# A graph network on one core: eight one-hots of cells in flight instead of four while the edge counts are built

## The chip, the cores and the metric

The kernel runs on one core of a Trainium2 chip. The time is the device time of one execution in microseconds. The profile shows the engines TensorE (PE, its weight loads as PEld), VectorE (DVE), ScalarE (ACT), GpSimd (POOL), and SyncE (SP), which issues most of the transfers.

## The reference, cut to what matters

There are 3125 nodes of 256 features and 50000 edges, sorted by destination. Four graph layers follow each other, each added to its input and layer-normalised:

```python
edge_index = jnp.stack([src, dst])
x = _layernorm(x + _L0_gnn_ref(x, edge_index, W, b))           # normalised sum over neighbours
x = _layernorm(x + _L1_gnn_ref(x, src, dst, Wq, bq, ...))      # attention over the edges, 4 heads, gate
x = _layernorm(x + _L2_gnn_ref(x, edge_index, weight, attn_l, attn_r))
x = _layernorm(x + _L3_gnn_ref(x, W1, b1, W2, b2, edge_index)) # mean over neighbours
```

The first and the last need, for each node, the sum of its neighbours' rows, `segment_sum(x[src], dst)`. The kernel does not gather rows for these two. It builds the table of counts (how many edges go from node s to node d) once and multiplies it with the features.

## The kernel before, in words

**The build of the counts.** The destinations are cut into 200 windows of 16 nodes (`WIN`). For a window, the counts are a table of 25 x 16 = 400 cells (`CELLS`) on each of 128 partitions: partition and cell together name a pair of source and destination. A table takes one of the eight PSUM banks. The edges are laid out in 600 items (`NI`) of 128 edges, each item for one window. For an item i, VectorE makes two one-hots: a cell one-hot (L1392, 128 edges x 400 cells, bf16) and a place one-hot (L1380, 128 edges x 128 partitions), which is made for eight items at once. TensorE multiplies them into the bank of the window (L998); a matmul adds 128 edges to the counts.

The loop is written out for 75 groups of eight items. VectorE makes one place one-hot of eight, then eight cell one-hots. The place one-hots have four buffers of eight in `mask` (`at_place`); the cell one-hots have four buffers in `maskT` (`cells`). A cell one-hot is one tensor_scalar on VectorE and signals `cell_hot`; it waits on `built`, which every matmul raises, until the matmul that read its buffer four items before is done (L1390). `built` is raised once before the loop by the matmuls that open the banks (L985), hence the wait for `i - 2`.

TensorE's queue for a group: load eight registers with the banks of the eight items (L990), wait for the place one-hot, load the number of the last item's window into a register and wait until ScalarE has emptied that window's bank (L993), and then for each item wait for its cell one-hot (L996) and multiply (L998). The engine's instruction queue runs through these in order, so a register load stands ahead of each burst of eight matmuls.

ScalarE takes each finished window: it loads from `done_at` after which matmul the window is complete (L767), copies the bank to a strip in `aux` (L769), and multiplies the bank by zero (L771), which raises `emptied`. Eight windows are a strip of 1.6 MB; SyncE stores 23 of the 25 strips to `counts_t` (L489), with two strip buffers in turn.

**Behind the build.** VectorE goes on alone at once with the weights of the skip gate, L1395 to L1402, where L1397 writes `prod`, the first 1024 words of `pairs`; then it finds where runs of equal destinations begin (L1405 to L1407), makes the ends (L1412) that TensorE spreads with two matmuls (L880), and works out the gates (L1419 to L1428). Only then does it transpose the strips' counts (L1490), which SyncE stores. TensorE starts the first layer's sums with the strips (L1036) when ScalarE has emptied the last bank; its part of `spread_ends` stands behind sixteen products of the first strip (32 records). Later stages are attention over the edges, the third layer and the last layer's sums (L1144). `pairs` also holds `win_of` and `bank_of`, from word 848 on, which the register loads of the build read; from then on it holds the attention loop's products and destination rows.

Of the kernel before, what the change touches and what calls it, by code (L numbers as in the profile page):

```python
# [6 lines left out]
BF16 = mybir.dt.bfloat16  # L7
# [31 lines left out]
CELLS = USED * WIN  # L39
IP, IC = 120, 5  # L40
NI = IP * IC
# [44 lines left out]
def gnn_kernel(nc, x, edges, edges_t, w_all, w_l2, bias, attn, wgate, scalars, out):  # L86
# [15 lines left out]
    with ctx:  # L102
        def sb(name, shape, dt=F32):
            return ctx.enter_context(nc.sbuf_tensor(name, shape, dt))

        def sem(name):
            return ctx.enter_context(nc.semaphore(name))
# [36 lines left out]
        columns = arena[:, bias_at + 9 * D:bias_at + 9 * D + 2 * NI].rearrange("p (s i) -> p s i", s=2)  # L144
        mask = sb("mask", [P, 2, GRP, P])
        maskT = sb("maskT", [P, GRP, P])
        pairs = sb("pairs", [P, 2 * GRP * P])
# [60 lines left out]
        def within(tensor, at, shape, dt=F32):  # L208

            words = 1  # L210
            for n in shape[1:]:
                words *= n
            names = "tabc"[:len(tensor.shape) - 1]
            flat = tensor[:].rearrange(f"p {' '.join(names)} -> p ({' '.join(names)})") if len(names) > 1 else tensor[:]
            flat = flat[0:shape[0], at:at + words]
            flat = flat if dt == F32 else flat.bitcast(dt)
            names = "xyz"[:len(shape) - 1]
            sizes = dict(zip(names, shape[1:]))
            sizes.pop(names[0])
            return flat.rearrange(f"p ({' '.join(names)}) -> p {' '.join(names)}", **sizes) if len(names) > 1 else flat  # L220
# [36 lines left out]
        first_row, last_row, items, start, off, doff = (within(aux, 5992 + n * NT, [P, NT]) for n in range(6))  # L257
# [19 lines left out]
        below = within(acc[1], 5408, [P, P // WIN - 1, P])  # L277
        win_of = within(pairs, 848, [P, NI], I32)
        bank_of = within(pairs, 848 + NI, [P, NI], I32)
        cells = maskT[:].rearrange("p g e -> p (g e)").bitcast(BF16)[:, 0:4 * CELLS].rearrange(  # L280
            "p (s c) -> p s c", s=4)
        cell_row = iota_w[:].bitcast(F16)
        done_at = stage_xT[0:1, 0:WINS].bitcast(I32)
        turned_counts = [within(mask, 0, [P, USED, SQ]), within(mask, 4 * GRP * P // 4, [P, USED, SQ]),
# [6 lines left out]
        zero_b = within(ring, 2 * NW + P // 2, [P, P // 2]).bitcast(BF16)  # L291
# [22 lines left out]
        ps = ctx.enter_context(nc.psum_tensor("ps", [P, 8, 512], F32))  # L314
# [57 lines left out]
        tables_ready, emptied, built = sem("tables_ready"), sem("emptied"), sem("built")  # L372
# [28 lines left out]
        def strip_of(j):  # L401
            return early_strips[1 - j] if j < 2 else late_strips[j % 2]
# [462 lines left out]
        def _(pe):  # L865
# [51 lines left out]
            def counts(first, last):  # L917
                def step(p):
                    for group in range(first, last + 1):
# [5 lines left out]
                      skip_group_check=True).then_inc(deg_full, 1)  # L925
# [4 lines left out]
            for n in range(P // WIN - 1):  # L930
                mm = pe.matmul(ps[:, 5, n * NT:(n + 1) * NT], below[:, n, :], deg[:], start=True, stop=True)
# [4 lines left out]
                      stop=True).then_inc(cum_ready, 1)  # L936
# [21 lines left out]
            for g in range(IC):  # L958
                mm = pe.matmul(ps[:, 6 + g // 4, g % 4 * IP:(g % 4 + 1) * IP], ones[0:IP, :], win_diag[:, g, :],
                               start=True, stop=True)  # L960
            mm.then_inc(wins_full, 1)
            pe.wait_ge(diag_ready, 1)
            for g in range(4):
                mm = pe.matmul(ps[:, 5, g * WG:(g + 1) * WG], ones[0:WG, :], tile_diag[:, g, :],
                               start=True, stop=True)
# [16 lines left out]
            pe.wait_ge(tables_ready, 1)  # L982
            pe.wait_ge(block_out, NB)
            for n in range(BANKS):
                mm = pe.matmul(ps[:, n, 0:CELLS], zero_b, cells[:, 0, :], start=True, stop=False, skip_group_check=True)  # L985
            mm.then_inc(built, 1)
            pe.sem_inc(emptied, BANKS)
            bank_regs = [pe.alloc_register(f"bank{j}") for j in range(GRP)]
            for g in range(NI // GRP):
                pe.load(bank_regs, bank_of[0:1, g * GRP:(g + 1) * GRP])  # L990
                pe.wait_ge(low_hot, g + 1)
                last = (g + 1) * GRP
                pe.wait_ge(emptied, pe.value_load(win_of[0:1, last - 1:last], min_val=1, max_val=WINS))  # L993
                for j in range(GRP):
                    i = g * GRP + j
                    pe.wait_ge(cell_hot, i + 1)  # L996
                    bank = pe.snap(bank_regs[j], min_val=0, max_val=BANKS - 1)
                    pe.matmul(ps[:, bass.ds(bank, 1), 0:CELLS].rearrange("p a b -> p (a b)"), at_place[:, g % 4, j, :],  # L998
                              cells[:, i % 4, :], start=False, stop=False, skip_group_check=True).then_inc(built, 1)

            def turn_tile(x_tile):
                pe.wait_ge(staged, QKVS * NT + x_tile + 1)
# [23 lines left out]
            for k in range(NT + 2):  # L1026
# [5 lines left out]
                for n in range(QPT):  # L1032
                    if j is not None:
                        at, count = PARTS[n]
                        for h in range(at, at + count):
                            mm = pe.matmul(ps[:, k % 2, 0:D], strip_of(j)[:, h, :], acc[0][:, h, 0:D],  # L1036
                                           start=h == 0, stop=h == USED - 1)
# [4 lines left out]
                    elif k == 1 and n == 0:  # L1042
                        pe.matmul(ps[:, k % 2, 0:D], ident[:], acc[0][:, TILES[k], 0:D], start=True,
                                  stop=True).then_inc(neighbours, 1)
# [43 lines left out]
            for s in range(NQ + QPB + 1):  # L1088
# [11 lines left out]
                if ends_a_block:  # L1100
                    pe.wait_ge(ends_made, b + 1)
                    pe.matmul(ps[:, 6, P:P + 2 * BLK], same_head[:], placed.rearrange("p s w -> p (s w)"),
                              start=True, stop=True).then_inc(ends_over, 1)
# [7 lines left out]
                if ends_a_block:  # L1111
# [4 lines left out]
                    if b > 0:  # L1116
                        pe.wait_ge(factor_in, b)
                        pe.matmul(ps[:, 6, 3 * P:3 * P + H], ones[:], sel_f, start=True,
                                  stop=True).then_inc(factor_over, 1)
# [19 lines left out]
            for h in range(USED):  # L1139
# [3 lines left out]
                for t in range(USED):  # L1143
                    mm = pe.matmul(ps[:, 6 + h % 2, 0:SW], node_cols[h % 3][:, t * P:(t + 1) * P], acc[0][:, t, 0:SW],  # L1144
                                   start=t == 0, stop=t == USED - 1)
# [3 lines left out]
        def _(v):  # L1149
            chain = [0]  # L1150

            def link(ins):

                chain[0] += 1
                ins.then_inc(dve_seq, 1)
                v.wait_ge(dve_seq, chain[0])

            def bias(n, count=1):
                return bias_bc[:, n * D:(n + count) * D]
# [212 lines left out]
                               dstl[:, 0:NW].unsqueeze(2).to_broadcast([P, NW, H])))  # L1372
            v.sem_inc(keys_ready, 1)

            v.memset(cells[:, 0, :], 0.0).then_inc(tables_ready, 1)

            def make_low_hot(g):

                shape3 = [P, GRP, P]
                v.tensor_tensor(at_place[:, g % 4, :, :], iota_b.unsqueeze(1).to_broadcast(shape3),  # L1380
                                columns[:, 0, g * GRP:(g + 1) * GRP].unsqueeze(2).to_broadcast(shape3),
                                ALU.is_equal).then_inc(low_hot, 1)

            v.wait_ge(built, 1)
            for g in range(NI // GRP):
                if g >= 4:
                    v.wait_ge(built, (g - 3) * GRP + 1)
                make_low_hot(g)
                for i in range(g * GRP, (g + 1) * GRP):
                    if i >= 4:  # L1390
                        v.wait_ge(built, i - 2)
                    v.tensor_scalar(cells[:, i % 4, :], cell_row, columns[:, 1, i:i + 1], None,  # L1392
                                    ALU.is_equal).then_inc(cell_hot, 1)

            link(v.tensor_tensor(wgate_bc[:, 0:D], wgate_bc[:, 0:D], wgate_bc[:, 2 * D:3 * D], ALU.add))  # L1395
            for n, row in enumerate((w_sb[:, 0, 4 * D:5 * D], w_sb[:, 1, 4 * D:5 * D], bias(4))):
                link(v.tensor_tensor(prod[:, 0, 0:D], row, wgate_bc[:, 0:D], ALU.mult))  # L1397
# [440 lines left out]
```

## Time and profile before

| | us |
|---|---|
| median of 3 runs | 2091.45 |
| lowest and highest | 2087.73, 2092.34 |
| profiled execution, its own time | 2085.04 |
| its span, first to last instruction | 2083.5 |
| busy in it: PE, DVE, ACT, POOL | 1524.3, 1307.7, 798.5, 540.7 |
| build of the counts, first to last burst of L998 | 187.86 to 478.71 |

The page's own forty slices show how the engines share the span; each digit is the busy share of a slice of 52 us in tenths, PEclk the granted TensorE clock in tenths of full speed:

```profile
PE   5844655667999999868778777788702505899998
DVE  7566888886444434358999999999777407311111
ACT  1222556552011101105677776677737505300000
PEclk8566677679999999967999999989956857999999
```

The build is the fourth to ninth slice.

### The profile page before, as it was taken

What the parts mean: (1) busy time and instruction counts of PE and PEld (TensorE: products, weight loads), DVE (VectorE), ACT (ScalarE), POOL (GpSimd) and SP (SyncE); (2) the same over time, 40 slices, a digit from 0 to 9 for tenths busy, and PEclk for the clock granted to TensorE, in tenths of its full rate; (3) what the DMA queues carried; (4) which work ended last, traced back from release to release, by engine and by line L of the source; (5) the groups of instructions that cost most, each with busy time, mean ns of one, the idle gap of its engine ahead of it and who ended that gap; (6) DMA issues with size and microseconds to landing.
All of it is one profiled execution on the core that took longest, in us unless ns stands there. A gap on an engine that the chain in (4) does not pass through costs nothing.

```text
span 2083.5 us, 26623 instructions
## 1 busy us (share of the span) xinstructions
PE 1524.3 (73%) x6327; PEld 1097.2 (53%) x6327; DVE 1307.7 (63%) x3141; ACT 798.5 (38%) x2714; POOL 540.7 (26%) x582
## 2 busy tenths in 40 slices
PE   5844655667999999868778777788702505899998
PEld 3632222225777777635556555556401304788887
DVE  7566888886444434358999999999777407311111
ACT  1222556552011101105677776677737505300000
POOL 0010000000000000057777777777103372100000
PEclk8566677679999999967999999989956857999999
DMA  4001333333566766568787777877340220698894
GB/s 161 0 14 42 134 151 126 158 126 126 214 238 249 270 240 233 187 201 252 246 240 234 241 237 241 238 232 236 119 130 11 65 54 6 127 181 163 162 170 79
DMA packets 201572, 340.19 MB, mean 163 GB/s; under 512 B 33489, under 2 KB 137179, under 8 KB 195291
## 3 DMA queue, kind: packets, MB, share of 16 engines
q1 hardware_dynamic: 165739, 225.23, 36.3%
q0 software_dynamic: 35712, 113.55, 18.1%
q8 instruction: 51, 0.84, 0.2%
q14 instruction: 70, 0.57, 0.1%
HBM read 236.31 MB, written 99.66 MB: 161 GB/s over the span
## 4 chain that ended last, share of the span: by engine, by line
PE 48%; DVE 27%; issue 15%; ACT 4%; DVEq 3%; POOL 1%; DMA 1%; ACTq 1%; SPq 0%; POOLq 0%
PE ps L1144 13%; PE ps L1036 12%; DVE maskT L1392 6%; PE ps L1072 5%; DVE acc L1566 4%; DVE mask L1380 3%; PE ps L1083 3%; PE ps L1015 2%; PE ps L998 2%; PE ps L1019 2%; DVE pairs L1542 2%; ACT arena L829 2%; DVE maskT L1521 1%; PE ps L912 1%; POOL arena L679 1%
## 5 line engine op out<-in xcount | busy, mean ns | idle before, releaser
L679 POOL DMA_INDIRECT arena<-vq_table,srcT x416 | 420.9, 1012 | 165.7 <-issue 98.6
L829 ACT ACTIVATE arena<-arena 128x64 f32<-128x64 f32 x1664 | 398.5, 334 | 0.4
L1072 PE MATMUL ps<-aux,maskT 128*128 x832 | 253.6, 434 | 54.1 <-DVE maskT L1521 47.7
L1083 PE MATMUL ps<-arena,mask 128*128 128x260 f32 x832 | 254.4, 421 | 30.5 <-DVE acc L1566 18.5
L1144 PE MATMUL ps<-acc,arena 128*128 128x257 f32 x1250 | 271.1, 380 | 0.5 <-DVEq L1777 0.5
L998 PE MATMUL ps<-maskT,mask 128*128 128x400 bf16 x600 | 176.7, 434 | 118.2 <-DVE maskT L1392 90.8
L1036 PE MATMUL ps<-acc,arena 128*128 128x256 f32 x1150 | 259.7, 379 | 0.0
L1144 PEld LDWEIGHTS ps<-acc,arena 128*128 128x128 f32 x1250 | 237.4, 190 | 34.2 <-DVEq L1777 0.9
L1036 PEld LDWEIGHTS ps<-acc,arena 128*128 128x128 f32 x1150 | 216.7, 190 | 48.6 <-issue 22.5
L1072 PEld LDWEIGHTS ps<-aux,maskT 128*128 128x128 f32 x832 | 169.0, 214 | 120.1 <-issue 96.8
L1083 PEld LDWEIGHTS ps<-arena,mask 128*128 128x128 f32 x832 | 158.4, 204 | 86.9 <-ACT arena L829 44.5
L1392 DVE TENSOR_SCALAR maskT<-iota_w,arena 128x400 bf16<-128x400 f16 x600 | 162.2, 319 | 53.3 <-PE ps L998 52.2
L668 POOL COPY arena<-stage_xT 128x256 f32<-128x256 f32 x26 | 10.4, 402 | 712.3 <-ACT stage_xT L795 711.2
L998 PEld LDWEIGHTS ps<-maskT,mask 128*128 128x128 bf16 x600 | 63.5, 106 | 231.9 <-issue 206.9
L1566 DVE TENSOR_TENSOR acc<-acc,ps 128x260 f32 x416 | 172.1, 414 | 20.8 <-PE ps L1083 15.7
L903 PE MATMUL ps<-ident,stage_xT 128*128 128x128 f32 x78 | 24.7, 330 | 197.9 <-issue 166.6
L1542 DVE TENSOR_TENSOR pairs<-ps,arena 128x512 f32<-128x512 f32 x208 | 141.7, 681 | 16.4 <-DMA arena<-vq_table,srcT 15.9
L769 ACT COPY aux<-ps 128x400 f32<-128x400 f32 x200 | 98.8, 494 | 124.9 <-PE ps L998 118.5
L1783 DVE TENSOR_SCALAR rcnt<-ps 128x1 f32<-128x1 f32 x25 | 3.9, 158 | 219.5 <-PE ps L1144 219.5
L1551 DVE TENSOR_REDUCE arena<-pairs 128x8 f32<-128x512 f32 x208 | 140.7, 677 | 0.6
L903 PEld LDWEIGHTS ps<-ident,stage_xT 128*128 128x128 f32 x78 | 12.0, 154 | 206.6 <-issue 176.5
L862 ACT ACTIVATE sd<-mv,eps_col 128x1 f32<-128x1 f32 x25 | 7.4, 295 | 266.2 <-DVE mv L1791 266.2
(331 smaller groups left out, 1941.0 us busy)
## 6 DMA issues: line engine op xcount, KB each, us to landing
arena<-counts SPq DMA_DIRECT2D x96, 400.0 KB, 7.2
counts_t<-aux SPq DMA_DIRECT2D x23, 1600.0 KB, 5.2
arena<-counts_t SPq DMA_DIRECT2D x23, 1600.0 KB, 7.4
pairs<-dst_rows SPq DMA_DIRECT2D x104, 256.0 KB, 4.7
counts<-mask SPq DMA_DIRECT2D x50, 400.0 KB, 5.1
counts<-maskT SPq DMA_DIRECT2D x25, 400.0 KB, 5.3
counts<-pairs SPq DMA_DIRECT2D x25, 400.0 KB, 5.4
vq_table<-arena SPq DMA_DIRECT2D x26, 256.0 KB, 2.0
```

Of the source, the lines that this page charges most:

```text
L679: pool.indirect_dma_start(out=slots[:, i % SLOTS, :], out_offset=None, in_=vq_table, in_offset=bass.IndirectOffsetOnAxis(ap=srcT[:, i:i + ...
L769: nc.scalar.copy(early_strips[(t + 1) % 2][:, :, n * WIN:(n + 1) * WIN], bank.rearrange("p (h d) -> p h d", d=WIN))
L829: ins = nc.scalar.mul(rows, rows, slots[:, i % SLOTS, D + h:D + h + 1])
L998: pe.matmul(ps[:, bass.ds(bank, 1), 0:CELLS].rearrange("p a b -> p (a b)"), at_place[:, g % 4, j, :], cells[:, i % 4, :], start=False, sto ...
L1036: mm = pe.matmul(ps[:, k % 2, 0:D], strip_of(j)[:, h, :], acc[0][:, h, 0:D], start=h == 0, stop=h == USED - 1)
L1072: mm = pe.matmul(ps[:, q % 3, n * D:(n + 1) * D], maskT[:, s % 2 * QUAD + q % 2 * 2 + n, :], aux[:, bass.ds(tiles[q % 4 * 2 + n], 1), :].r ...
L1083: pe.matmul(ps[:, 3 + i % 3, 0:D + H], mask[:, i // GRP % 2, i % GRP, :], slots[:, i % SLOTS, 0:D + H], start=True, stop=True).then_inc(v_ ...
L1144: mm = pe.matmul(ps[:, 6 + h % 2, 0:SW], node_cols[h % 3][:, t * P:(t + 1) * P], acc[0][:, t, 0:SW], start=t == 0, stop=t == USED - 1)
L1392: v.tensor_scalar(cells[:, i % 4, :], cell_row, columns[:, 1, i:i + 1], None, ALU.is_equal).then_inc(cell_hot, 1)
L1542: v.tensor_tensor(prod[:, q % 2, :].rearrange("p (a b) -> p a b", a=2), ps[:, q % 3, :].rearrange("p (a b) -> p a b", a=2), slots[:, i % S ...
L1551: v.tensor_reduce(score[:, b % 2, at:at + 2, :].rearrange("p w h -> p (w h)"), prod[:, q % 2, :].rearrange("p (g d) -> p g d", d=HD), X_AX ...
L1566: v.tensor_tensor(into, into, ps[:, 3 + i % 3, 0:D + H], ALU.add).then_inc(v_added, 1)
```

## The change

The cell one-hots get eight buffers: four in `maskT` as before and four in the first 800 words of `pairs`. A cell one-hot waits for the matmul eight items before, and the matmul reads buffer `i % 8`. Since `prod` lies over the new buffers, VectorE waits for all matmuls of the build ahead of L1395.

```diff
-        cells = maskT[:].rearrange("p g e -> p (g e)").bitcast(BF16)[:, 0:4 * CELLS].rearrange(
-            "p (s c) -> p s c", s=4)
+        cells = [flat.bitcast(BF16)[:, 0:4 * CELLS].rearrange("p (s c) -> p s c", s=4)[:, n, :]
+                 for flat in (maskT[:].rearrange("p g e -> p (g e)"), pairs[:, 0:2 * CELLS]) for n in range(4)]
...
-                mm = pe.matmul(ps[:, n, 0:CELLS], zero_b, cells[:, 0, :], start=True, stop=False, skip_group_check=True)
+                mm = pe.matmul(ps[:, n, 0:CELLS], zero_b, cells[0], start=True, stop=False, skip_group_check=True)
...
-                              cells[:, i % 4, :], start=False, stop=False, skip_group_check=True).then_inc(built, 1)
+                              cells[i % 8], start=False, stop=False, skip_group_check=True).then_inc(built, 1)
...
-            v.memset(cells[:, 0, :], 0.0).then_inc(tables_ready, 1)
+            v.memset(cells[0], 0.0).then_inc(tables_ready, 1)
...
                 make_low_hot(g)
                 for i in range(g * GRP, (g + 1) * GRP):
-                    if i >= 4:
-                        v.wait_ge(built, i - 2)
-                    v.tensor_scalar(cells[:, i % 4, :], cell_row, columns[:, 1, i:i + 1], None,
+                    if i >= 8:
+                        v.wait_ge(built, i - 6)
+                    v.tensor_scalar(cells[i % 8], cell_row, columns[:, 1, i:i + 1], None,
                                     ALU.is_equal).then_inc(cell_hot, 1)
 
+            v.wait_ge(built, NI + 1)
             link(v.tensor_tensor(wgate_bc[:, 0:D], wgate_bc[:, 0:D], wgate_bc[:, 2 * D:3 * D], ALU.add))
```

## Rows read from the trace of the kernel before

**Rows 1.** The page's chain that ended last: shares of the span by line.

```profile
PE ps L1144 13%; PE ps L1036 12%; DVE maskT L1392 6%; PE ps L1072 5%; DVE acc L1566 4%; DVE mask L1380 3%; PE ps L1083 3%; PE ps L1015 2%; PE ps L998 2%; PE ps L1019 2%; DVE pairs L1542 2%; ACT arena L829 2%; DVE maskT L1521 1%; PE ps L912 1%; POOL arena L679 1%
```

**Rows 2.** The page's costliest groups: busy us, mean ns | idle us before, its releaser.

```profile
L998 PE MATMUL ps<-maskT,mask 128*128 128x400 bf16 x600 | 176.7, 434 | 118.2 <-DVE maskT L1392 90.8
...
L1392 DVE TENSOR_SCALAR maskT<-iota_w,arena 128x400 bf16<-128x400 f16 x600 | 162.2, 319 | 53.3 <-PE ps L998 52.2
...
L769 ACT COPY aux<-ps 128x400 f32<-128x400 f32 x200 | 98.8, 494 | 124.9 <-PE ps L998 118.5
```

**Rows 3.** Busy us by engine in the stretch of the build; then clock, DMA share, GB/s.

```profile
187.86:478.71 290.85, 174.80 (x593) 62.70 (x593) 237.95 (x667) 172.80 (x398) 0.00 (x0) 0.74 0.31 130
```

**Rows 4.** Timeline from 300 us (start, length, engine, line): bursts at 1.2 GHz.

```profile
302.32 2.85 PE L998 MATMUL ps<-maskT,mask 128*128 128x400 bf16 x8 [1.37 <-DVE maskT L1392]
302.88 1.32 DVE L1392 TENSOR_SCALAR maskT<-iota_w,arena 128x400 bf16<-128x400 f16 x4 [0.52 <-PE ps L998]
...
304.12 1.22 DVE L1380 TENSOR_TENSOR mask<-arena 128x1024 bf16<-128x1024 bf16 x1
...
306.24 2.85 PE L998 MATMUL ps<-maskT,mask 128*128 128x400 bf16 x8 [1.07 <-DVE maskT L1392]
...
310.96 1.51 PE L998 MATMUL ps<-maskT,mask 128*128 128x400 bf16 x4 [1.88 <-DVE maskT L1392]
```

**Rows 5.** Timeline from 254 us: one spacing of bursts at 2.4 GHz.

```profile
256.41 1.89 PE L998 MATMUL ps<-maskT,mask 128*128 128x400 bf16 x8 [1.07 <-DVE maskT L1392]
256.79 1.02 DVE L1392 TENSOR_SCALAR maskT<-iota_w,arena 128x400 bf16<-128x400 f16 x4 [0.35 <-PE ps L998]
...
257.72 1.22 DVE L1380 TENSOR_TENSOR mask<-arena 128x1024 bf16<-128x1024 bf16 x1
...
258.86 1.02 DVE L1392 TENSOR_SCALAR maskT<-iota_w,arena 128x400 bf16<-128x400 f16 x4
...
259.84 0.34 PE L998 MATMUL ps<-maskT,mask 128*128 128x400 bf16 x1 [1.54 <-DVE maskT L1392]
```

**Rows 6.** Chain of waits at 223 us: four matmuls whose cells stand ready, 2.4 GHz.

```profile
222.94 0.85 PE ps L998 x4
```

**Rows 7.** TensorE's timeline from 254 us: bursts behind a long register load.

```profile
264.29 1.89 PE L998 MATMUL ps<-maskT,mask 128*128 128x400 bf16 x8 [2.56 <-DVE maskT L1392]
...
275.46 2.26 PE L998 MATMUL ps<-maskT,mask 128*128 128x400 bf16 x8 [2.40 <-ACT ps L771]
...
282.84 2.85 PE L998 MATMUL ps<-maskT,mask 128*128 128x400 bf16 x8 [1.07 <-ACT ps L771]
287.25 2.85 PE L998 MATMUL ps<-maskT,mask 128*128 128x400 bf16 x8 [1.56 <-DVE maskT L1392]
```

**Rows 8.** Register loads, L990 (ns: least, median, most), all, then one; a weight load.

```profile
L990 PEldq TENSOR_LOAD <-pairs x75: 587/592/1828, 183.1 to 476.8; - x75
...
L990 PEldq TENSOR_LOAD <-pairs x1: 1718/1718/1718, 308.3 to 308.3; - x1
...
308.25 0.11 PEld L998 LDWEIGHTS ps<-maskT,mask 128*128 128x128 bf16 x1 [0.23 <-issue]
```

**Rows 9.** The stores of strips, their landing, and ScalarE's register loads.

```profile
L489 SPq DMA_DIRECT2D counts_t<-aux x23: 319/319/331, 198.3 to 459.0; - x23
...
DMA to landing us min/median/max: 5.2/5.2/5.9
...
L767 ACTq TENSOR_LOAD <-stage_xT x200: 271/281/901, 182.5 to 477.4; - x100
```

**Rows 10.** Timeline from 478 us: the end of the build and what starts behind it.

```profile
478.71 1.89 PE L998 MATMUL ps<-maskT,mask 128*128 128x400 bf16 x8 [1.55 <-DVE maskT L1392]
...
480.02 0.42 DVE L1395 TENSOR_TENSOR wgate_bc<-wgate_bc 128x256 f32<-128x256 f32 x1
...
481.57 7.17 PE L1036 MATMUL ps<-acc,aux 128*128 128x256 f32 x32 [0.98 <-ACT ps L771]
...
490.02 1.66 PE L880 MATMUL ps<-arena,same_head 128*128 128x416 f32 x4 [1.27 <-DVE arena L1412]
```

## The prediction

> **What bounds the kernel now.** I read the profile from the outside in. The page's chain of waits comes first: TensorE has 48% of it, yet VectorE's lines 1392 and 1380, the makers of the one-hots, hold 6% and 3% of the span in it, and line 998, the build's matmul, another 2% [rows 1]. So the build of the counts is paced between two engines. The costliest groups say the same from both sides: the 600 matmuls of L998 were kept idle 118.2 us, 90.8 of it put down to L1392, and L1392 was kept idle 53.3 us by L998 [rows 2]. ScalarE, which empties the windows, waited 118.5 us for L998 and is no bound. Next, the stretches: from the first burst of eight matmuls (187.86) to the last (478.71) there are 290.85 us for 74 spacings. TensorE is busy 174.8 of them and VectorE 238.0, at a mean granted clock of 0.74, so about half of the time is at 1.2 GHz and half at 2.4 [rows 3].
>
> Then one spacing at each clock, instruction by instruction. At 1.2 GHz [rows 4] a burst starts at 302.32; cell 4 of the next bundle of eight waits for its first matmul and starts at 302.88 (0.56 later); cells 4 to 7 follow at the matmuls' pace and the place one-hot of the group after starts at 304.12 (1.24); it takes 1.22, to 305.34; the next burst starts at 306.24 (0.90). Sum 3.92. At 2.4 GHz [rows 5]: 256.41, 256.79 (0.38), 257.72 (0.93), 258.94 (1.22), 259.84 (0.90). Sum 3.43. Every part is a link of one closed loop: matmul 0 releases cell 4, cells 4 to 7 hold up the place one-hot, and TensorE can't read the number of the window nor start before it has that one-hot. Neither engine is full: it is the buffer of four that closes the loop.
>
> The 74 spacings fall into four kinds, by TensorE's clock and by whether the load of eight bank registers ahead of the burst was a short or a long one. I sorted the bursts by the start of each; the first of each kind that the rows show is named.
> - 1.2 GHz, short load: 23 of them, 90.3 us in all, mean 3.92 [rows 4].
> - 2.4 GHz, short load: 28, 96.6 us, mean 3.45 [rows 5].
> - 2.4 GHz, long load: 12, 52.5 us, mean 4.38 (259.84 to 264.29 is 4.45) [rows 5, 7].
> - 1.2 GHz, long load: 11, 51.5 us, mean 4.68 (282.84 to 287.25 is 4.41) [rows 7].
>
> The load has a median of 592 ns and a largest of 1828 [rows 8]. There are 23 long ones (1.41 to 1.83 us), and 23 stores of strips [rows 9]: each store is followed by exactly one, beginning 1.9 to 3.4 us after its issue. The store lands after 5.2 us; ScalarE's own register loads go from 281 to as much as 901 ns in the same stretches [rows 9]. I take it as a cost of the transfer beside it, which the change leaves.
>
> **The change part by part.** *The wait of a cell moves from four matmuls back to eight.* The loop above opens: cells 4 to 7 of a group wait for matmuls 4 to 7 of the group before, long done. What each engine needs of its own is late next.
>
> VectorE alone: four cells from start to start take 257.72 - 256.79 = 0.93, the place one-hot holds the next cell off by 258.86 - 257.72 = 1.14 [rows 5]. 2 x 0.93 + 1.14 = 3.00 us per group.
>
> TensorE alone at 1.2 GHz: in the burst of 306.24 the last weight load starts at 308.25 and the register load right behind it at 308.3, 2.04 after the burst's start [rows 8]. A short one takes 0.59; the window's load and what stands between it and the burst take 0.9 (the next burst is at 310.96, and the long load begun at 308.3 took 1.718) [rows 4, 8]; 0.90 is also what lies between the end of a place one-hot and its burst where that is the last to come, for the same reason. The sum is 2.04 + 0.59 + 0.90 = 3.53.
>
> TensorE alone at 2.4 GHz: with its cells ready, matmuls start (0.85 - 0.34) / 3 = 0.17 apart [rows 6], half the 0.333 of the slow bursts ((2.85 - 0.54) / 7 = 0.33) [rows 4]. The eighth would start at 7 x 0.17 = 1.19 and the register load about 0.1 ahead of it, at 1.09; now, with cells 4 to 7 made to order, it comes at 1.57. Then 1.09 + 0.59 + 0.90 = 2.58, under VectorE's 3.00, so VectorE bounds these groups.
>
> The terms:
> - 23 at 1.2 GHz, short load: 3.92 - 3.53 = 0.39 each, 9.0 us.
> - 28 at 2.4 GHz, short load: 3.45 - 3.00 = 0.45 each, 12.6 us.
> - 12 at 2.4 GHz, long load: the load begins 1.57 - 1.09 = 0.48 sooner, 5.8 us.
> - 11 at 1.2 GHz, long load: already TensorE's own chain (2.04 + 1.72 + 0.90 = 4.66 against a mean of 4.68). Nothing.
> - While a long load holds TensorE, VectorE now runs on until eight cells stand ready, and the two groups behind go at TensorE's 2.58 and not at 3.00. That is at most 12 x 2 x 0.42 = 10.1 us, at least nothing where the clock has dropped meanwhile. I take 7, nearer the upper end, because a store comes only every third group and so both groups usually lie before the next.
>
> *The new wait for all of the build's matmuls ahead of line 1395.* It is needed because `prod` lies where cells 4 to 7 now are. VectorE went on at 480.02, while the last burst ended at 478.71 + 1.89 = 480.60 [rows 10]. Everything behind it on VectorE is the path: the skip gate, the row starts, the ends for the spread matmul (490.02) [rows 10], then the first transposes of counts and their stores. It costs 0.6 us, whole. Bounds: nothing if VectorE is the later one anyway (its last cell ends then just ahead of the burst's end), and 2.85 + 0.04 = 2.9 us if a whole slow burst is still to come [rows 4].
>
> *Two further loops on these buffers.* The place one-hots wait for four groups back as before, and TensorE's wait for emptied banks reaches eight windows, three groups, back. ScalarE takes 494 + 501 ns a window (the pair of L769 and L771; the first in rows 2), 2.65 us for the 200 / 75 = 2.67 windows of a group, and a little more beside a store. That is below 3.00, so I charge nothing; with it as the bound of a 2.4 GHz group I would still be at 3.0. The change of the cells' address and the matmul's operand cost nothing I can find a reason for: same shapes, same strides, another buffer. A twentieth of 0.23 us per cell either way would be 600 x 0.012 = 7 us; I take nothing, and keep it in the range.
>
> Sum: 9.0 + 12.6 + 5.8 + 7 - 0.6 = 33.8, say 34 us. Behind the build everything hangs on VectorE's chain and on transfers issued behind it, and no start in it is held by an earlier job still under way: TensorE had waited 1.27 us for the ends at 490.02 [rows 10]. So the gain shifts the rest as a whole. The profiled execution took 2085.04 us (span 2083.5 and 1.5 around it) and would take 2051; it is 6.4 us under the median of the runs, 2091.45, so the median comes to 2057.5.
>
> **The clock.** The split between the kinds is the largest unknown. The burst at 275.46 took 2.26 us, between the 1.89 of a fast and the 2.85 of a slow one: the clock fell within it, and TensorE had idled 2.40 us behind a long load before. Behind 2.56 us of idling, at 264.29, it did not fall [rows 7]. With long gaps now 0.3 to 0.5 us shorter at 2.4 GHz and the others down from 1.54 to about 1.1, I expect a little more time at 2.4 GHz, if anything. By the terms above the 34 slow groups would take (23 x 3.53 + 11 x 4.68) / 34 = 3.90 each and the fast ones about 3.05, so a group that changes its level is worth 0.85 us, and ten of them 8.5.
>
> The Trainium skill ("TensorE: Matmul & The Clock Gate", Part 1, "What's actually happening") puts it so: "the default state is throttled, and activity releases the throttle." The idling ahead of the falls agrees with it; taken to its end it would give the first rival below, 2026, and the forecast if the gaps behind the stores go on resetting the clock.
>
> **The rivals.**
> *The denser build stays at 2.4 GHz.* Shorter gaps keep TensorE awake, and all 74 spacings are VectorE's 3.00, with long loads mostly absorbed: 74 x 3.05 = 226 against 290.8. Gain 65, time 2026. For it: the last bursts, behind the last store, all lie at 2.4 GHz already (the 1.89 us burst at 478.71) [rows 10]. Against: the gaps behind a long load are still over 2 us.
> *The clock lies low, or long loads come twice per store.* All at 1.2 GHz: 51 x 3.53 + 23 x 4.66 = 287, gain 3, time 2088. Or: bursts now come every 3.0 to 3.5 us and a store lands in 5.2, so a second load may fall into it: 23 x 1.2 = 28 us given back, gain 6, time 2085. Against the second: a long load itself puts the next one 1.8 + 0.9 + 1.1 = 3.8 us on, and the latest of the 23 long ones began 3.4 us after its store's issue. Either in part gives about 2078.
> *Slower.* The new wait turns against the kernel if the build ends at 1.2 GHz: then its price is 2.9 us, and the first strip's 32 matmul records ahead of the spread matmul take twice their 7.17 us, 7 us more, of which 1.3 is free [rows 10]. That is 8.6 us late. It decides once the build gains less than that, which needs it at 1.2 GHz nearly throughout (gain 3): 2097.
> *The change doesn't do what it says:* VectorE doesn't get ahead since something else of the loop stays, as the banks or the place one-hots; the 0.6 us remain and the time is 2092. The counts of the waits speak against it (i - 6 is matmul i - 8).
>
> **How the numbers follow.** The forecast, 2057.5, has a chance of 0.66, with 2047 to 2068 as its own range; all at 2.4 GHz 0.12; low clock or doubled long loads 0.15 (a third of it within the limit of no change); slower 0.03; no effect 0.04. A measurement of this kernel tells 0.2%, about 4 us, from no change. The first two and two thirds of the third are faster: 0.88. Same: 0.05 + 0.04 = 0.09. Slower: 0.03. The range goes up to 2076, most of the partial third case, and down to 2036, where some 25 of the 34 slow groups have gone over to 2.4 GHz beside the sum.
>
> **What would show it.** In the changed kernel's profile VectorE's idle ahead of L1392 (53 us) falls below 20 where the cells wait no more; bursts come 3.0 us apart at 2.4 GHz and 3.5 at 1.2, and the spacings with a long load at 1.2 GHz stay at 4.7; the first strip's stage begins 34 us sooner and everything behind it by as much; a wait of VectorE for L998 ahead of L1395 of about 0.6 us appears. I am wrong if the mean clock of the build leaves 0.65 to 0.85, if there are more than 23 long loads, or if the stages behind the build take up or give back over 5 us.

## The result, and the profile after

The changed kernel takes 2024.20 us in the median of four runs (2022.76 to 2025.99), against 2089.59 us for the kernel before in the runs beside it. The ratio is 0.9687, with a 95% interval of 0.967 to 0.9704. The gain is 65 us where I had forecast 34, and the time lies 12 us under my range. In the profiled executions the span went from 2083.5 to 2022.5 us, 61.0 less; that of before lay 4.6 us under its runs' median, hence the difference to 65.

The page's chain by line, and two of its costliest groups (busy us, mean ns | idle us before, its releaser), to set beside [rows 1] and [rows 2]:

```profile
PE ps L1144 13%; PE ps L1036 12%; PE ps L1072 5%; DVE mask L1380 4%; DVE acc L1567 4%; DVE pairs L1392 4%; DVE maskT L1392 4%; PE ps L1083 3%; PE ps L1015 3%; PE ps L1019 2%; DVE maskT L1522 2%; ACT arena L829 2%; DVE pairs L1543 1%; PE ps L912 1%; POOL arena L679 1%
...
L998 PE MATMUL ps<-maskT,mask 128*128 128x400 bf16 x300 | 76.0, 384 | 98.3 <-DVE pairs L1392 76.0
...
L769 ACT COPY aux<-ps 128x400 f32<-128x400 f32 x200 | 99.2, 496 | 65.9 <-PE ps L998 60.3
```

L998 has left the chain's list; of the build only VectorE's lines are in it, with 12% of a shorter span. The matmuls are now two groups of 300, by the buffer that they read. ScalarE waits 60 us for them, half of what it did.

The gain is where it was forecast, and nowhere else. The stretch from the first burst to the last is 229.16 us (290.85 before, [rows 3]), 61.7 less. What lies outside this stretch took 1792.7 us before and takes 1793.3. The view of the stretch, with busy time of PE, PEld, DVE, ACT and POOL, then the mean granted clock, the DMA share and GB/s:

```profile
187.68:416.84 229.16, 133.12 (x592) 62.90 (x593) 227.81 (x667) 169.33 (x397) 0.00 (x0) 0.90 0.40 166
```

Two numbers stand out. VectorE is busy 227.8 of 229.2 us; it hardly ever stands idle. And the mean clock is 0.90, not 0.74: by the clock's records 47 us of the stretch lay at 1.2 GHz, against 153 us before. The second number looks like the explanation of the miss. It is not, as the experiments show.

L1392's instructions (ns: least, median, most) and what they waited for, to set beside the 53.3 us of [rows 2]:

```profile
L1392 DVE TENSOR_SCALAR maskT<-iota_w,arena x300: 311/316/325, 186.6 to 416.6; 128x400 bf16<-128x400 f16 x150
L1392 DVE TENSOR_SCALAR pairs<-iota_w,arena x300: 311/316/325, 187.6 to 417.5; 128x400 bf16<-128x400 f16 x150
...
  PE ps L998: 0.7, 3
...
  PE ps L998: 89.0, 53
```

The idle time that the view puts down to the matmuls is 0.7 us in all, and a cell one-hot costs the same in `pairs` as in `maskT`. VectorE's timeline around 258 us, the same kind of stretch as [rows 5]:

```profile
255.33 1.22 DVE L1380 TENSOR_TENSOR mask<-arena 128x1024 bf16<-128x1024 bf16 x1
256.74 1.02 DVE L1392 TENSOR_SCALAR maskT<-iota_w,arena 128x400 bf16<-128x400 f16 x4 [0.19 <-PE ps L998]
257.68 1.02 DVE L1392 TENSOR_SCALAR pairs<-iota_w,arena 128x400 bf16<-128x400 f16 x4
258.61 1.22 DVE L1380 TENSOR_TENSOR mask<-arena 128x1024 bf16<-128x1024 bf16 x1
...
261.61 1.22 DVE L1380 TENSOR_TENSOR mask<-arena 128x1024 bf16<-128x1024 bf16 x1
```

From 258.61 to 261.61 it is the 3.00 us that I had worked out for VectorE alone; 63 of its 74 steps are 3.0. The other eleven take 3.15 to 4.10 us and hold 7.0 us more than 3.00 each. One of them:

```profile
302.45 1.22 DVE L1380 TENSOR_TENSOR mask<-arena 128x1024 bf16<-128x1024 bf16 x1
303.66 1.32 DVE L1392 TENSOR_SCALAR maskT<-iota_w,arena 128x400 bf16<-128x400 f16 x4
305.00 1.32 DVE L1392 TENSOR_SCALAR pairs<-iota_w,arena 128x400 bf16<-128x400 f16 x4
306.24 1.22 DVE L1380 TENSOR_TENSOR mask<-arena 128x1024 bf16<-128x1024 bf16 x1
```

Four cells take 1.32 us here and not 1.02: they start 0.33 us apart, the spacing of the matmuls at 1.2 GHz, because the eight buffers are full and each cell waits for a matmul. VectorE counts as busy all the same, since a cell one-hot lasts 0.32 us. So neither the busy time nor the 0.7 us of idle time shows the size of these 7.0 us; the steps do.

The 0.19 us ahead of 256.74 is the buffer of eight running full too, behind a long register load, whose burst TensorE's timeline shows at 256.36:

```profile
256.36 0.85 PE L998 MATMUL ps<-maskT,mask 128*128 128x400 bf16 x4 [2.74 <-DVE pairs L1392]
...
258.83 0.85 PE L998 MATMUL ps<-maskT,mask 128*128 128x400 bf16 x4 [0.95 <-DVE pairs L1392]
...
261.33 0.85 PE L998 MATMUL ps<-maskT,mask 128*128 128x400 bf16 x4 [0.97 <-DVE pairs L1392]
```

After a long load TensorE catches up at 2.47 and 2.50 us a group (I had 2.58). The view puts the idle time down to L1392, whose cells had been there for over a microsecond; what the burst waited for are the two register loads, which the view doesn't count.

Now the place where the prediction failed, a burst at 1.2 GHz. TensorE's timeline:

```profile
303.12 1.51 PE L998 MATMUL ps<-maskT,mask 128*128 128x400 bf16 x4 [2.96 <-DVE pairs L1392]
304.42 1.54 PE L998 MATMUL ps<-pairs,mask 128*128 128x400 bf16 x4
305.75 1.17 PE L998 MATMUL ps<-maskT,mask 128*128 128x400 bf16 x4
```

and the two register loads of the next group in it (ns, start in us), L990 and L993:

```profile
L990 PEldq TENSOR_LOAD <-pairs x1: 593/593/593, 304.1 to 304.1; - x1
...
L993 PEldq TENSOR_LOAD <-pairs x1: 302/302/302, 304.8 to 304.8; - x1
```

The burst starts at 303.12 and the next at 305.75, 2.64 later by the unrounded starts, with no idle time between them. The load of bank registers begins at 304.1, 1.0 us after the burst's start, when four of its eight matmuls haven't started. In [rows 8] it came 2.04 us after it.

The new wait ahead of the skip gate (the line is L1396 now) is there, at the price forecast:

```profile
418.40 0.42 DVE L1396 TENSOR_TENSOR wgate_bc<-wgate_bc 128x256 f32<-128x256 f32 x1 [0.60 <-PE ps L998]
```

### The profile page after: what moved, and what is told of

It reads as the page before. It is cut to its first block, busy times and chain, and to the rows that moved or that the text cites. A ratio compares the mean times of both kernels' runs of the same rounds, so it can differ in the third digit from the quotient of the medians.

```text
span 2022.5 us, 26623 instructions
## 1 busy us (share of the span) xinstructions
PE 1486.6 (74%) x6327; PEld 1102.1 (54%) x6327; DVE 1295.8 (64%) x3141; ACT 795.3 (39%) x2714; POOL 537.6 (27%) x582
## 4 chain that ended last, share of the span: by engine, by line
PE 47%; DVE 29%; issue 14%; ACT 4%; DVEq 3%; POOL 2%; DMA 1%; ACTq 1%; SPq 0%; POOLq 0%
PE ps L1144 13%; PE ps L1036 12%; PE ps L1072 5%; DVE mask L1380 4%; DVE acc L1567 4%; DVE pairs L1392 4%; DVE maskT L1392 4%; PE ps L1083 3%; PE ps L1015 3%; PE ps L1019 2%; DVE maskT L1522 2%; ACT arena L829 2%; DVE pairs L1543 1%; PE ps L912 1%; POOL arena L679 1%
## 5 line engine op out<-in xcount | busy, mean ns | idle before, releaser
L1072 PE MATMUL ps<-aux,maskT 128*128 x832 | 245.4, 422 | 53.9 <-DVE maskT L1522 47.4
L1072 PEld LDWEIGHTS ps<-aux,maskT 128*128 128x128 f32 x832 | 162.7, 207 | 118.9 <-issue 97.9
L1083 PEld LDWEIGHTS ps<-arena,mask 128*128 128x128 f32 x832 | 163.8, 209 | 85.9 <-ACT arena L829 41.6
L998 PE MATMUL ps<-maskT,mask 128*128 128x400 bf16 x300 | 76.0, 384 | 98.3 <-DVE pairs L1392 76.0
L998 PEld LDWEIGHTS ps<-maskT,mask 128*128 128x128 bf16 x300 | 31.2, 104 | 142.4 <-issue 133.6
L771 ACT ACTIVATE ps<-ps 128x400 f32<-128x400 f32 x200 | 100.7, 504 | 0.0
```

Source lines behind the costliest of these rows:

```text
L771: nc.scalar.mul(bank, bank, 0.0).then_inc(emptied, 1)
L1072: mm = pe.matmul(ps[:, q % 3, n * D:(n + 1) * D], maskT[:, s % 2 * QUAD + q % 2 * 2 + n, :], aux[:, bass.ds(tiles[q % 4 * 2 + n], 1), :].r ...
L1083: pe.matmul(ps[:, 3 + i % 3, 0:D + H], mask[:, i // GRP % 2, i % GRP, :], slots[:, i % SLOTS, 0:D + H], start=True, stop=True).then_inc(v_ ...
```

## The experiments

Two theories stood against each other. *The loop:* with its cells ready, TensorE's sequencer runs ahead of its matmuls, so its own need per group is about 2.5 to 2.7 us at either clock, and VectorE's 3.00 bounds every group. *The clock:* the step for 1.2 GHz was right, and the gain beyond the forecast came because the denser bursts held the clock at 2.4 GHz.

### The buffers without the wait

```diff
-                    if i >= 8:
-                        v.wait_ge(built, i - 6)
+                    if i >= 4:
+                        v.wait_ge(built, i - 2)
```

> Eight buffers, four of them in pairs, and the new wait ahead of L1395, but a cell still waits for the matmul four items back. If the gain comes from opening the loop alone: 2090, the kernel before and 0.6 us of the new wait; VectorE idle ahead of L1392 some 52 us, clock of the build 0.74. If writing the cells to another place has a share in it, the time is below 2085.

Measured: 2087.12 us against 2088.31 beside it, ratio 1.000 (0.999 to 1.0009). The stretch of the build:

```profile
187.22:479.67 292.45, 178.23 (x593) 63.12 (x593) 238.96 (x667) 173.60 (x398) 0.00 (x0) 0.71 0.31 130
```

Where the one-hots lie is worth nothing either way. All of the gain hangs on how far back the wait reaches. The 0.6 us are too small for this comparison.

### Five, six and seven in flight

The same line, with `i >= 5` and `built, i - 3`, then `i >= 6` and `i - 4`, then `i >= 7` and `i - 5`.

> A cell waits for the matmul five items back. Theory of the loop: three cells and not four lie in it, so it takes 0.38 + 3 x 0.233 + 1.22 + 0.90 = 3.20 us at 2.4 GHz and 3.58 at 1.2; groups with a long load 4.3. 23 x 4.3 + 51 x 3.4 = 272 us for the build, 2067 in all. Theory of the clock (the gain beyond the forecast came because the clock stays up): no middle value, the time near that of one of the two kernels, and low with the clock at 0.9, high with it at 0.75.

> Six items back. Theory of the loop: 0.38 + 2 x 0.233 + 1.22 + 0.90 = 2.97 at 2.4 GHz (VectorE's own 3.00 takes over), 3.25 at 1.2. The short-load groups have nearly all of the gain, but VectorE can't get a whole group ahead while a long load holds TensorE: 23 x 4.3 + 51 x 3.07 = 256 us, 2051 in all. Theory of the clock: as the eight-deep kernel, 2024, if the clock of the build is 0.9.

> Seven items back. Theory of the loop: 0.38 + 0.233 + 1.22 + 0.90 = 2.73, so the group behind each long load takes about 2.75 and the rest VectorE's 3.00: 23 x 4.3 + 23 x 2.75 + 28 x 3.00 = 246 us, 2041 in all. Theory of the clock: 2024.

| in flight | expected by the loop, us | measured, us | ratio, 95% interval | build, us | clock in it |
|---|---|---|---|---|---|
| 4 (before) | | 2088.31 | 1 | 290.85 | 0.74 |
| 5 | 2067 | 2069.46 | 0.9909 (0.9892 to 0.9925) | 273.48 | 0.82 |
| 6 | 2051 | 2052.72 | 0.9829 (0.9813 to 0.9846) | 259.78 | 0.88 |
| 7 | 2041 | 2044.28 | 0.9789 (0.9772 to 0.9805) | 248.68 | 0.90 |
| 8 (after) | | 2024.20 | 0.9687 (0.967 to 0.9704) | 229.16 | 0.90 |

The last row's ratio is to the 2089.59 us beside it. The time goes down in steps that the loop gives to within 4 us, not in one jump. The clock goes up in steps too, so from four to six the table alone doesn't part the two; but from seven to eight the clock stays at 0.90 and the build still loses 19.5 us. TensorE's timeline with five in flight, two starts of bursts at 2.4 GHz:

```profile
306.62 0.85 PE L998 MATMUL ps<-maskT,mask 128*128 128x400 bf16 x4 [1.55 <-ACT ps L771]
...
309.83 0.85 PE L998 MATMUL ps<-maskT,mask 128*128 128x400 bf16 x4 [1.55 <-DVE maskT L1392]
```

3.21 us apart, and 3.20 was worked out. With six in flight, two at 2.4 GHz and then two at 1.2:

```profile
300.30 0.85 PE L998 MATMUL ps<-maskT,mask 128*128 128x400 bf16 x4 [1.45 <-DVE maskT L1392]
...
303.30 0.85 PE L998 MATMUL ps<-maskT,mask 128*128 128x400 bf16 x4 [1.48 <-DVE maskT L1392]
...
310.79 1.51 PE L998 MATMUL ps<-maskT,mask 128*128 128x400 bf16 x4 [1.29 <-DVE maskT L1392]
...
314.03 1.51 PE L998 MATMUL ps<-maskT,mask 128*128 128x400 bf16 x4 [0.40 <-ACT ps L771]
```

3.00 and 3.24 apart (worked out: 3.00 and 3.25). The 3.24 alone refutes the prediction's step: TensorE alone was to need 3.53 at 1.2 GHz. With seven in flight the group behind each long load still takes what the loop gives (2.73 to 2.81 us), since its eighth cell waits for its own group's first matmul. VectorE's and TensorE's timelines there:

```profile
303.82 0.32 DVE L1392 TENSOR_SCALAR pairs<-iota_w,arena 128x400 bf16<-128x400 f16 x1 [1.12 <-PE ps L998]
...
303.44 0.85 PE L998 MATMUL ps<-maskT,mask 128*128 128x400 bf16 x4 [2.95 <-DVE pairs L1392]
```

VectorE waits so once behind each of the 23 long loads, 24.5 us in all; in the kernel after 0.7 us of it are left. Only with eight can VectorE put a whole group, and the next place one-hot behind it, in store while a long load holds TensorE; the two groups after it then mostly go at 2.5.

### The matmuls at half speed

A matmul of zeros into the same bank goes ahead of each real one, in the kernel after (shown) and, with `cells[:, i % 4, :]`, in the kernel before:

```diff
+                    if True:
+                        pe.matmul(ps[:, bass.ds(bank, 1), 0:CELLS].rearrange("p a b -> p (a b)"), zero_b, cells[i % 8],
+                                  start=False, stop=False, skip_group_check=True)
```

> The kernel after, with a matmul of zeros into the same bank ahead of each real one, so that an item costs TensorE at 2.4 GHz what it costs at 1.2 (0.33 us). My new theory: TensorE's queue runs ahead of its matmuls once the cells stand ready, so the register load overlaps the burst, 16 x 0.167 = 2.67 us stay under VectorE's 3.00, and the time rises by no more than the dispatch of the further instructions, 0 to 15 us: 2024 to 2039. The prediction's step (load behind the burst, 3.53 a group at that pace): 74 x 0.5 = 37 us more, 2061.

> The kernel before, with the same zero matmuls. Both theories have the matmuls' time inside the loop of four: each group at 2.4 GHz now takes what a group at 1.2 took, 3.92 with a short load and 4.68 with a long one: 51 x 3.92 + 23 x 4.68 = 308 us against 291, 2107. If the clock were what counts, the higher activity would shorten the build.

Eight deep: 2024.84 us, ratio 0.9704 (0.9688 to 0.9721), and the kernel after has 2024.20 and 0.9687 (0.967 to 0.9704); the intervals overlap. The build:

```profile
188.04:417.81 229.77, 206.86 (x1185) 113.23 (x1184) 228.74 (x666) 174.48 (x397) 0.00 (x0) 0.99 0.40 165
```

Four deep: 2106.84 us (expected 2107), ratio 1.0096 (1.0079 to 1.0113):

```profile
187.93:498.36 310.43, 217.01 (x1185) 111.09 (x1184) 249.33 (x666) 175.75 (x398) 0.00 (x0) 0.99 0.29 122
```

Both lie at 2.4 GHz nearly throughout, and an item costs the array the 0.33 us that it costs at 1.2. With four in flight this adds 19.6 us to the build, since matmuls 0 to 3 are links of the loop; with eight it adds 0.6. So at an item cost of 0.33 us throughout, the changed kernel is as fast to within these intervals, and the clock can't be the cause of its gain.

### The clock alone

The zero matmul ahead of the last two items of a group only (`if j >= 6:`), in the kernel before.

> The kernel before, with zero matmuls ahead of the last two items of each group alone: 25% more columns a group, outside the loop, since only matmuls 0 to 3 release cells. It asks what the clock by itself is worth at depth four. If all of the build lies at 2.4 GHz: 51 x 3.45 + 23 x 4.38 = 277 us, 14 less than before, 2076. If the clock is the cause of the change's gain, it is tens of us less; if the clock stays at 0.74, 2090 to 2095.

Measured: 2080.23 us, ratio 0.997 (0.9958 to 0.9983).

```profile
187.80:472.02 284.22, 179.73 (x741) 71.14 (x741) 232.37 (x666) 172.19 (x398) 0.00 (x0) 0.90 0.32 134
```

The clock rose to the 0.90 of the kernel after, with 58 us at 1.2 GHz instead of 153, and the build shrank by 6.6 us. That is what the clock brings on its own at four in flight when it rises as far as in the kernel after, a tenth of the change's 61.7 us.

### Sixteen in flight

```diff
-                 for flat in (maskT[:].rearrange("p g e -> p (g e)"), pairs[:, 0:2 * CELLS]) for n in range(4)]
+                 for flat in (maskT[:].rearrange("p g e -> p (g e)"), pairs[:, 0:2 * CELLS],
+                              starts[:, 0:2 * CELLS], starts[:, 2 * CELLS:4 * CELLS]) for n in range(4)]
...
-                    if i >= 8:
-                        v.wait_ge(built, i - 6)
+                    if i >= 16:
+                        v.wait_ge(built, i - 14)
```

> Sixteen one-hots in flight, the further eight in starts. Eight deep, the build takes 229.2 us against 74 x 3.00 = 222.2 of VectorE without a stop, so at most 7 us are left: 2017 if it is the eight buffers that stop VectorE behind a long load, 2024 if it is the banks or the four buffers of the place one-hots.

Measured: 2018.64 us, ratio 0.9674 (0.9658 to 0.969). The intervals of this and the kernel after overlap, so by the times alone it isn't shown faster; the build is 5.8 us shorter, VectorE 223.1 of 223.3 us busy:

```profile
187.23:410.56 223.33, 130.02 (x592) 62.06 (x593) 223.11 (x671) 168.13 (x396) 0.00 (x0) 0.91 0.41 170
```

This is VectorE's floor, 74 x 3.00 = 222 us: every one of the 74 steps is 3.0 now, and the eleven longer ones of the kernel after are gone.

### Half of the place one-hots left out

```diff
-                make_low_hot(g)
+                if g % 2 == 0:
+                    make_low_hot(g)
+                else:
+                    v.memset(at_place[:, g % 4, 0, 0:8], 0.0).then_inc(low_hot, 1)
```

> The kernel after without the place one-hots of every second group (8 columns are set instead, so the counts are wrong): VectorE's 3.00 us a group fall to about 2.5. If VectorE were the only bound, the build would take 74 x 2.5 = 185 us, 44 less: 1980. By what I now think of TensorE alone (51 groups x 2.5 with short loads, 23 x 4.35 with long ones) it takes 51 x 2.5 + 23 x 4.35 = 228 us whatever VectorE does, so the time falls by no more than 1 to 6 us: 2018 to 2023.

Measured: 2018.66 us, ratio 0.9657 (0.9641 to 0.9673); the build:

```profile
188.21:411.00 222.79, 135.15 (x592) 63.44 (x593) 193.54 (x670) 168.50 (x396) 0.00 (x0) 0.88 0.41 170
```

With 34 us of VectorE's work gone (227.8 to 193.5) the build is 6.4 us shorter, and VectorE stands idle 28.3 us for L998. TensorE's chain of register loads and bursts stands right behind VectorE as the bound. My sum for it, 228 us, was 5 too high.

### Each strip stored twice

```diff
+                sp.dma_start(spare_t[t, :, :], early_strips[(t + 1) % 2].rearrange("p h d -> p (h d)")
+                             ).then_inc(strip_stored[t % 2], 16)
```

The semaphore's targets double with it.

> The kernel before, with each strip stored a second time, to a table that nobody reads. If the long register loads are what a store does to the loads beside it, the stretch in which loads are long doubles to some 9 us after the issue, two to three of the three loads a strip are long (46 to 60 and not 23), and the time rises by 23 x 0.9 to 23 x 1.8 = 21 to 41 us: 2108 to 2128. If they come from anything else of a strip's turn (ScalarE's change of buffer, the emptied banks), there are still 23 and the time stays.

> The same in the kernel after. Here a strip takes TensorE 2.5 + 2.5 + 4.3 = 9.3 us and VectorE 9.0; with a second and perhaps a third long pair of loads TensorE needs 11.1 to 12.9, which no buffer of VectorE's hides: 25 x 1.8 to 25 x 3.6 = 45 to 90 us more, 2069 to 2114. If VectorE alone were the bound, with slack on TensorE, it would be under 20 us more.

Four deep: 2112.84 us, ratio 1.011 (1.0093 to 1.0127), 24 more than the kernel before, as expected. Eight deep: 2062.23, ratio 0.9865 (0.9848 to 0.9882), 38 more than the kernel after. The load of bank registers and the load of the window's number (L993 and L996 in these kernels), four deep:

```profile
L993 PEldq TENSOR_LOAD <-pairs x75: 588/670/1855, 183.4 to 503.5; - x75
...
L996 PEldq TENSOR_LOAD <-pairs x75: 299/304/970, 187.4 to 504.5; - x75
```

and eight deep:

```profile
L993 PEldq TENSOR_LOAD <-pairs x75: 587/1431/1929, 183.2 to 452.7; - x75
...
L996 PEldq TENSOR_LOAD <-pairs x75: 301/899/989, 187.1 to 453.7; - x75
```

Counting loads of over 0.65 and 0.35 us, there are 48 long bank loads and 46 long window loads eight deep (25 and 23 with single stores) and 40 and 23 four deep (23 and 4). Four deep, 40 is under the 46 to 60 that I had set, but not the 23 that another cause would have left. So the long loads come from the stores. The 38 us are under the 45 I had set as the least, as a second long pair costs 1.8 us at most and not always all of it; they are over the 20 that VectorE as sole bound would have allowed. Four deep, 249 of 317 us lay at 1.2 GHz, which has a share in its 24 us that I did not separate.

## Why the prediction was wrong, point by point

**The closed loop of four: right.** Its sum gave 2.97 to 3.25 for six and 3.20 to 3.58 for five in flight, and these spacings were measured (five in flight: 3.20 at the least at 2.4 GHz and 3.58 in the mean at 1.2, with short loads).

**VectorE alone, 3.00 us: right** in 63 of 74 steps; the other eleven, paced by the matmuls, added 7.0 us.

**TensorE alone at 2.4 GHz, 2.58 us: right in kind.** It is 2.47 to 2.50. The bursts don't come 3.0 us apart, as I had said they would: behind a long load they come at 2.5, 2.5 and 4.3 or so, and 3.1 is only their mean.

**TensorE alone at 1.2 GHz, 3.53 us: the step that failed.** I read 2.04 us from a burst's start to the next register load off a row of the kernel before and took it for TensorE's own need. It was a part of the loop: the eighth weight load there waited for the eighth cell, which waited for the fourth matmul. VectorE's timeline has these four cells in the burst of [rows 8], ending at 308.11, just ahead of the weight load at 308.25:

```profile
306.79 1.32 DVE L1392 TENSOR_SCALAR maskT<-iota_w,arena 128x400 bf16<-128x400 f16 x4 [0.52 <-PE ps L998]
```

With cells ready the register load comes 1.0 us after the burst's start, beside the matmuls, and the groups are 2.64 us apart, in the row shown and in the mean of the 19 spacings with a short load that begin at 1.2 GHz. So the 23 spacings with a short load did not stop at 3.53, and VectorE's 3.00 on the average became the bound for them too; the 11 with a long one were not "already TensorE's own chain". For 2.4 GHz I had asked what changes in the row once the cells stand ready; for 1.2 I had not.

The Trainium skill ("TensorE: Matmul & The Clock Gate", the table of its head, with "Part 2", "Step-by-step") gives TensorE an instruction queue 64 deep, from which weight loads are pulled ahead of matmuls in flight. The trace agrees that there is a queue: the register load at 304.1 stands behind eight matmuls of which four have not begun. No run here shows how deep it is.

The size of the miss comes out of this step alone. My terms left (149.1 - 25.4) / 40 = 3.09 us for each of the 40 groups at 2.4 GHz (the "about 3.05" of the prediction was a slip). All 74 at this figure are 228.8 us, and the build took 229.16. The 34 slow groups, for which I had forecast 9 us, hold the missing 27.

**Long loads.** The gain behind them, which I took at 7 us, was real (2.47 and 2.50 for the groups behind). Not foreseen was that the second load, L993, is long too in all 23 cases (up to 0.94 us), since it now comes while the store runs; the bank loads and window loads together rose from 94 to 104 us. Two of the 23 stores also met the bank loads of two groups, which makes 25 long ones: my sign "more than 23 long loads" came, though not at the price that I had given it. The buffers hide these loads: with sixteen in flight they take 103 us and the build is at VectorE's floor.

**The new wait, 0.6 us: right. Nothing given back behind the build: right**, 0.6 us in all. **Another buffer at no cost: right**, by the run with the old wait.

**The clock and the first rival.** Its number, 2026, was met and the mean clock of 0.90 left my bounds, but its mechanism is not the cause: at 0.33 us an item and eight in flight the time is the same, and the clock alone gave four in flight 6.6 us. For the clock itself these runs agree with the rule that I had cited of the Trainium skill ("TensorE: Matmul & The Clock Gate", Part 1, "What's actually happening"), that activity releases the throttle: zero matmuls took the mean clock of the kernel before from 0.74 to 0.90 and to 0.99, and the time at 1.2 GHz fell from 153 to 47 us as the bursts of the changed kernel moved together. But in the time of this kernel the clock had little share, and that the time came near the rival's 2026 is no evidence for it: in both theories VectorE's 3.00 us bounds every group.

## What to carry to other kernels

A time read off a trace between two instructions of one engine is that engine's need only if neither waited; before it enters a sum for the changed kernel, ask of each instruction in between what released it, at every clock and in every kind of group. To size a ring of buffers, work out the loop that it closes: here four buffers put a matmul, four cell one-hots, a place one-hot and the window's load in series, and each buffer more takes one cell out. At 2.4 GHz six buffers brought the loop under VectorE's own 3.00 us, and the seventh and eighth still took 30.6 us off the build, because they let the writer run on through the reader's occasional long stall. And an engine that counts as busy can still be paced by another: compare the spacing of its instructions with its own. When the clock moves together with the time, change the one without the other before naming it as the cause.

## What the runs showed of the hardware

A register load on TensorE's sequencer takes 0.59 us for eight registers and 0.30 for one; while a 1.6 MB store from on-chip memory runs it takes up to 1.83 and 0.94 us. Eight deep, twice the stores made twice as many long ones. The sequencer dispatched eight matmuls with their waits in 1.0 us and went on to the next register loads, whichever clock the array had.

Within the build, TensorE's clock fell in or right behind the idling that a long load brings, in both kernels. In the kernel before it then stayed at 1.2 GHz for three further bursts or more, which had at least 1.06 us of idling ahead of each. In the kernel after it was back at 2.4 within the next burst or two, which had at most 0.74 us and mostly none. Zero matmuls added to the kernel before raised its clock (0.74 to 0.90); how much of the change's own rise comes from the missing idle time was not separated.
